# One vision-transformer layer on eight cores: pixel rows made on chip, row tables spread by TensorE, and GpSimd's remainders held back

## The chip, the cores and the metric

The kernel runs on all 8 cores of one Trainium2 chip; each core computes 8 of the 64 images and no core waits for another. The metric is the device time of one execution in microseconds, which is that of the slowest core. Engines: TensorE (PE, its weight loads PEld), VectorE (DVE), ScalarE (ACT), GpSimd (POOL) and SyncE (SP), which issues all DMAs.

## The reference, cut to what matters

```python
# tokens: each 16x16 patch of 3 channels is a row of 768 numbers, 36 patches an image
z = layernorm(patches) * ln1_g + ln1_b          # over 768
z = layernorm(z @ W_proj + b_proj) * ln2_g + ln2_b   # over 256
h = concat([cls_token, z]) + pos_emb             # (64, 37, 256)
# attention, 16 heads of 16, biases on q, k, v
h = layernorm(h + attention(h) @ Wo.T + bo)
# second layer: attention from W_qkv, and 8 experts, the top 2 by softmax gate
gate = softmax(h @ W_gate + b_gate); top_g, top_i = top_k(gate, 2)
h = layernorm(h + attention2(h) + sum(top_g * (h @ W_experts[top_i] + b_experts[top_i])))
```

All numbers are float32. The layer norms subtract the mean and multiply by the inverse root of variance plus 1e-5.

## The kernel before

A core's 8 images of 37 tokens (one class token and 36 patches) are 296 rows, in three image tiles t = 0, 1, 2 of 2, 3 and 3 images, that is 74, 111 and 111 rows. Nothing loops at run time: each engine's program is a list of calls written out by hand, in the order in which they stand at the end of its block, and semaphores join the engines. An engine works its list strictly in that order.

The first layer norm is folded into the projection. The columns of pixels, xT[t] (128 x 6 x rows, 768 pixels by rows), are multiplied by ln1_g (`first_gains` on VectorE for tile 0, L1055; `gains(1)` and `gains(2)` on ScalarE, L473) and then projected with wp, six matmuls a tile (`embed`, L579). In tile 0 two further columns hold ln1_g and ln1_b themselves, so that two rows of its product are the sums that the mean and the offset need. `sums_out` (L480) copies these two rows, `spread_sums` (L756) spreads them over 111 rows with a matmul against `sel`, `sums_rows` (L483) copies one, s_neg, and `constant_row` (L1062) adds b_proj to the other, crow. The mean and variance of each row of pixels come from a second copy of the pixels, xt, with pixels along the row (`pixel_stats`, L867, and `pixel_mean`). Then per tile: `less_mean` (L878), `projected` (L887), `projected_stats`, `projected_mean`, `centred` (L904), and `tokens` (L912), which adds `table` and gives h. The inverse roots are made on GpSimd, `inverse_root(norm, t)` (L275): two instructions, an addition L279 and a power L281.

The tokens are turned (`turn_tokens`, L601, line L596 of `turn`), copied by ScalarE (`turned_tokens`, L417) and projected to keys, values and queries (`project_in`, L610, matmul L620), in batches: batch 0 is tile 0 and batch 1 is tiles 1 and 2. `keys` (L382, L389) copies keys from PSUM. `spread_keys` (L921, L927) makes four masked copies of the keys, kz. `scores(unit)` (L649, matmul L662) has twelve units: three tiles, two halves of the heads, two layers; units 0 and 1 are tile 0, unit 2 is the first of tile 1. `less_max` (L944, L950 and L951) takes the maximum and subtracts it, `exps` the exponential, `turn_probs` (L668, L672) turns it, `outputs` (L678, L690) multiplies by the values in vbd, which `turn_values` (L635, L643) and `block_values` (L930) make. `pick` (L954) and `divide` (L969) select and divide, L964 to L979; `turn_outputs` and `project` follow, then `residual`, `normed`, `turn_normed`, `gates` and the second layer.

The experts' weights we are split in two parts for faster multiplication: ScalarE rounds them to we_hi (`round_experts`, L434, L440), GpSimd makes the remainder we_lo (`experts_rest`, L290, L294), eight pieces each. `round_experts(0)` and `(1)` stand in ScalarE's list ahead of `keys(1)`. GpSimd's `experts_rest` calls stand behind `residual_bias(2)` and ahead of `inverse_root(2, 0)`. The products of the experts (`experts`, L727, L739) close TensorE's list.

SyncE issues the loads in this order: cst, xT0, wp, xT1, xt0, rows, xT2, xt1, xt2, wa, bo, Wo, bg, be, wb, we. `rows` holds five tables spread over 112 rows on the host: positions, what is added, ln2_g, b_proj and bo.

TensorE begins with WARM = 5 matmuls on zeros (L748). `keep_up` (L750, L754) is another, into the bank PT, placed where TensorE waits. Through `take` TensorE waits for the reader of what a bank held.

## Time and profile before

| what | us |
|---|---|
| median of 3 runs (lowest to highest) | 110.14 (109.53 to 111.38) |
| the profiled execution | 110.07 |
| its slowest core's span (core 1) | 108.2 |
| the other cores' spans | 105.5 to 107.5 |
| busy time on the page's core (span 107.5): TensorE, its weight loads | 89.6, 71.3 |
| VectorE, ScalarE, GpSimd | 66.5, 44.1, 43.1 |
| loaded from HBM | 7.32 MB |

### The profile page before, as it was taken

To read this page: it belongs to the slowest core of one execution; us is meant where nothing else is said; L and a number is where in the kernel's file an instruction comes from. 1 tells how busy PE (TensorE), PEld (TensorE's weight loads), DVE (VectorE), ACT (ScalarE), POOL (GpSimd) and SP (SyncE) were. 2 spreads that over 40 slices of the span, in tenths; PEclk is the share of its full clock that TensorE was granted. 3 is DMA by queue.
4 is the path that set the end of the run, shared out by engine and by line. 5 is a ranking of instruction groups with operands and counts; after the bars stand their busy time and mean duration, and the time that the engine had idled before them with its cause. 6 is when DMAs were issued, how large, how long until landed. Compare 5 with 4: busy or idle time off the path is not lost.

```text
span 107.5 us, 1770 instructions; the slowest of 8 cores (105.5 to 108.2 us)
## 1 busy us (share of the span) xinstructions
PE 89.6 (83%) x547; PEld 71.3 (66%) x547; DVE 66.5 (62%) x173; ACT 44.1 (41%) x116; POOL 43.1 (40%) x80
## 2 busy tenths in 40 slices
PE   4938899729999964999887799999999999999600
PEld 3706476529978854998677565998987577688300
DVE  1300407986503797787969786555897797276941
ACT  0002934001447893464255633656474351441300
POOL 6900050578608999000026244200043905634640
PEclk9997599985557999999999999999999999999995
DMA  2999999997000000000000000000000000100101
GB/s 44 154 323 274 263 259 319 428 409 244 9 6 0 0 0 0 3 6 0 0 0 0 0 9 0 0 0 0 0 0 9 0 0 0 28 0 0 42 0 42
DMA packets 2696, 7.72 MB, mean 72 GB/s; under 512 B 448, under 2 KB 1248, under 8 KB 2560
## 3 DMA queue, kind: packets, MB, share of 16 engines
q1 hardware_dynamic: 2688, 7.62, 23.8%
q8 instruction: 4, 0.07, 0.2%
q14 instruction: 4, 0.03, 0.1%
HBM read 7.32 MB, written 0.30 MB: 71 GB/s over the span
## 4 chain that ended last, share of the span: by engine, by line
PE 59%; DMA 11%; DVE 11%; POOL 5%; SPq 4%; issue 3%; ACT 3%; POOLq 1%; DVEq 0%; ACTq 0%
PE ps L739 15%; PE ps L620 13%; DMA xt<-in_xt 11%; PE ps L662 9%; PE ps L690 7%; DVE kz L927 5%; PE ps L672 3%; PE ps L643 3%; PE ps L754 2%; PE ps L596 2%; PE ps L702 2%; PE ps L725 2%; POOL rstd L281 2%; SPq L224 2%; POOL side L323 1%
## 5 line engine op out<-in xcount | busy, mean ns | idle before, releaser
L662 PE MATMUL ps<-kz,qz 64*111 64x148 f32 (+1 forms) x128 | 11.6, 311 | 2.4 <-DVE prob L951 2.3
L588 PE MATMUL ps<-wp,xT 128*111 128x256 f32 (+1 forms) x36 | 10.0, 436 | 2.8 <-DMA wp<-in_wp 2.2
L294 POOL TENSOR_TENSOR we_lo<-we,we_hi 128x512 fp32r<-128x512 f32 x8 | 10.4, 1333 | 3.6 <-ACT we_hi L440 3.6
L662 PEld LDWEIGHTS ps<-kz,qz 64*111 64x111 f32 (+1 forms) x128 | 8.4, 170 | 4.6 <-DVE kz L927 2.5
L279 POOL TENSOR_SCALAR var_eps<-mv 111x1 f32<-111x1 f32 (+1 forms) x12 | 3.2, 270 | 19.8 <-DVE mv L987 13.6
L588 PEld LDWEIGHTS ps<-wp,xT 128*111 128x111 f32 (+1 forms) x36 | 6.7, 192 | 6.4 <-issue 4.6
L927 DVE TENSOR_SCALAR kz<-kT,cst 128x148 f32<-128x148 f32 (+1 forms) x16 | 8.4, 587 | 3.9 <-ACT kT L389 3.9
L620 PE MATMUL ps<-hT,wa 128*128 128x74 f32 (+1 forms) x48 | 10.7, 393 | 0.0
L620 PEld LDWEIGHTS ps<-hT,wa 128*128 128x128 f32 x48 | 10.1, 267 | 0.6 <-issue 0.4
L690 PE MATMUL ps<-vbd,pT 111*111 111x153 f32 (+3 forms) x72 | 10.0, 273 | 0.1
L690 PEld LDWEIGHTS ps<-vbd,pT 111*111 111x111 f32 (+1 forms) x72 | 9.0, 164 | 1.4 <-issue 0.6
L950 DVE TENSOR_REDUCE mx<-ps 111x8 f32<-111x296 f32 (+1 forms) x12 | 5.5, 459 | 6.2 <-PE ps L662 6.1
L872 DVE BATCH_NORM_STATS2 stat<-xt 111x6 f32<-111x384 f32 (+1 forms) x6 | 3.1, 550 | 10.2 <-DMA xt<-in_xt 10.2
L456 ACT ACTIVATE oall<-ps 111x408 f32<-111x408 f32 (+1 forms) x12 | 5.6, 471 | 8.0 <-PE ps L690 8.0
L739 PE MATMUL ps<-we_hi,tT_hi 128*111 128x512 f32 (+1 forms) x24 | 8.2, 424 | 0.0
L470 ACT ACTIVATE scaled<-ps,comb 111x256 f32<-111x256 f32 (+1 forms) x12 | 5.0, 469 | 6.9 <-PE ps L739 6.9
L409 ACT ACTIVATE prob<-prob 111x296 f32<-111x296 f32 (+1 forms) x12 | 5.4, 447 | 5.8 <-DVE prob L951 5.8
L620 PE MATMUL ps<-tT,wb 128*128 128x74 f32 (+1 forms) x48 | 7.6, 314 | 0.0
L739 PE MATMUL ps<-we_lo,tT_hi 128*111 128x512 f32 (+1 forms) x24 | 7.5, 394 | 0.0
L323 POOL TENSOR_TENSOR side<-scaled,side 111x256 f32<-111x256 f32 (+1 forms) x6 | 4.6, 759 | 7.3 <-ACT scaled L470 6.9
L739 PE MATMUL ps<-we_hi,tT_lo 128*111 128x512 f32 (+1 forms) x24 | 7.5, 393 | 0.0
L1025 DVE SCALAR_TENSOR_TENSOR acc<-ps,comb,acc 111x256 f32<-111x256 f32 (+1 forms) x12 | 5.8, 480 | 2.7 <-PE ps L739 2.4
(96 smaller groups left out, 175.4 us busy)
## 6 DMA issues: line engine op xcount, KB each, us to landing
we<-in_we SPq DMA_DIRECT2D x1, 2048.0 KB
wp<-in_wp SPq DMA_DIRECT2D x1, 768.0 KB, 6.3
wa<-in_wa SPq DMA_DIRECT2D x1, 768.0 KB, 13.5
wb<-in_wb SPq DMA_DIRECT2D x1, 768.0 KB, 12.9
xt<-in_xt SPq DMA_DIRECT2D x2, 336.0 KB, 11.7
xT<-in_xT SPq DMA_DIRECT2D x2, 333.0 KB, 9.2
rows<-in_rows SPq DMA_DIRECT2D x1, 448.0 KB, 10.3
xT<-in_xT SPq DMA_DIRECT2D x1, 294.0 KB, 3.2
```

What stands on the lines that cost most here:

```text
L294: pool.tensor_tensor(we_lo[:, i, cut], we[:, i, cut], we_hi[:, i, cut].bitcast(F32), ALU.subtract)._wait_ge(wehi_made, DC * pair + i + 1). ...
L323: pool.tensor_tensor(side[0:m, t, :], scaled[0:m, q, k, :], other, ALU.add)._wait_ge(scaled_made, 4 * t + 2 * q + k + 1).then_inc(side_mad ...
L409: act.activation(p8, p8, ACT.Exp, scale=float(HD) ** -0.5).then_inc(exp_made, 1)
L456: act.activation(oall[0:m, g % 2, c, 0:n * HC * VW], bank(O)[0:m, 0:n * HC * VW], ACT.Copy)._wait_ge(o_ps, unit + 1).then_inc(oev_made, 1)
L588: last = pe.matmul(bank(EMBED[t])[0:XW[t], 0:D], xT[t][:, f, :], wp[:, f, :], start=(f == 0), stop=(f == FC - 1))
L620: last = pe.matmul(bank(to)[:, c * (n1 - n0):(c + 1) * (n1 - n0)], w[:, i, j * D + c * P:j * D + (c + 1) * P], src[:, i, n0:n1], start=(i ...
L662: last = pe.matmul(bank(SCORES + r)[0:m, 0:KW], qz[GROUP * r:GROUP * (r + 1), c, q0:q0 + m], kz[GROUP * r:GROUP * (r + 1), c, IMAGE0[t] + ...
L690: last = pe.matmul(out[:, :, KB * b * VW:KB * b * VW + w], pT[:, unit % 2, b * m:(b + 1) * m], vbd[:, t, 0:n, v0:v0 + w], start=True, stop ...
L739: last = pe.matmul(bank(b)[0:m, :], x[:, i, n0:n0 + m], w[:, i, 2 * pair * D:2 * (pair + 1) * D], start=(k == 0), stop=(k == len(terms) - 1))
L927: dve.tensor_scalar(kz[:, :, i0:i1, j * S:(j + 1) * S], kT[:, :, n0:n1].rearrange("p c (i k) -> p c i k", k=S), cst[:, C_KM + j:C_KM + j + ...
L950: dve.tensor_reduce(m8, score_banks(m), AX.X, ALU.max)._wait_ge(s_ps, unit + 1).then_inc(max_made, 1)
L1025: dve.scalar_tensor_tensor(out=acc[0:m, t, :], in0=bank(EXPERT[1])[0:m, k * D:(k + 1) * D], scalar=comb[0:m, t, e:e + 1], in1=acc[0:m, t, ...
```

## The change

The rows of pixels are no longer loaded. `turn_pixels(t)` makes them on TensorE from the columns, six transposes a tile into two PSUM banks, and `pixel_stats(t)` reads them there; for the last tile ScalarE's `last_stats` makes mean and variance in two passes instead. The columns stay unscaled in tiles 1 and 2: ScalarE scales wp once into wpg. The five row tables become a small table `few` (48 rows), which TensorE spreads with `pick_row` matmuls (`spread_rows`), and ScalarE copies (`spread_out`); the b_proj row stays in PSUM and is accumulated upon. cst and xT0 are one transfer, `head`, and wp comes in two halves. VectorE's list takes the head tile by tile, GpSimd's has `inverse_root(1, 0)` ahead of `inverse_root(0, 2)`. TensorE's list has eight dummies at the start instead of five, three in the head (`wait_up`, into bank VX) in place of two `keep_up`, and five further `keep_up` after the first layer. ScalarE's first instruction is an exponential of one column. `experts_rest` waits until all eight masked key pieces of the first layer are made.

```diff
-WARM = 5
+WARM = 8
+FILL = 6
...
@@ -220,24 +229,14 @@
         @block.sync
         def _(sp):
-            def pixels_turned(t):
+            half = FC // 2
+            sp.dma_start(head[:, :], a["head"]).then_inc(in_head, 16)
+            sp.dma_start(few[:, :], a["few"]).then_inc(in_few, 16)
+            for k in range(2):
+                sp.dma_start(wp[:, k * half:(k + 1) * half, :], a["wp"][:, k * half:(k + 1) * half, :]).then_inc(in_wp[k], 16)
+            for t in range(1, TILES):
                 sp.dma_start(xT[t][:, :, :], a[f"xT{t}"]).then_inc(in_xT[t], 16)
-            def pixels(t):
-                sp.dma_start(xt[0:PADDED[t], t, :], a[f"xt{t}"]).then_inc(in_xt[t], 16)
-            sp.dma_start(cst[:, :], a["cst"]).then_inc(in_cst, 16)
-            pixels_turned(0)
-            sp.dma_start(wp[:, :, :], a["wp"]).then_inc(in_wp, 16)
-            pixels_turned(1)
-            pixels(0)
-            sp.dma_start(rows[:, 0:R_BO, :], a["rows"][:, 0:R_BO, :]).then_inc(in_rows, 16)
-            pixels_turned(2)
-            pixels(1)
-            pixels(2)
             sp.dma_start(wa[:, :, 0:3 * D], a["wa"][:, :, 0:3 * D]).then_inc(in_wa, 16)
-            sp.dma_start(rows[:, R_BO, :], a["rows"][:, R_BO, :]).then_inc(in_bo, 16)
             sp.dma_start(wa[:, :, 3 * D:], a["wa"][:, :, 3 * D:]).then_inc(in_wo, 16)
             sp.dma_start(bg_row[:, :], a["bg"]).then_inc(in_we, 16)
             sp.dma_start(be[:, :], a["be"]).then_inc(in_we, 16)
...
-                pool.tensor_tensor(table[:, :], rows[0:FULL, R_POS, :], rows[0:FULL, R_ADD, :], ALU.add)._wait_ge(in_rows, 16).then_inc(table_made, 1)
             variances = ((mv_made, mv, rstd_made, rstd), (mv2_made, mv2, rstd2_made, rstd2),
                          (mv3_made, mv3, rstd3_made, rstd3), (mv4_made, mv4, rstd4_made, rstd4))
...
+                if norm == 0 and t == TILES - 1:
+                    pool.tensor_scalar(var_eps[0:m, norm, t:t + 1], variance[0:m, t, 1:2], 1.0 / PIX, EPS, ALU.mult, ALU.add
+                                       )._wait_ge(square_made, 1).then_inc(eps_added[norm], 1)
+                else:
+                    pool.tensor_scalar(var_eps[0:m, norm, t:t + 1], variance[0:m, t, 1:2], EPS, 1.0, ALU.add, ALU.mult
+                                       )._wait_ge(made, t + 1).then_inc(eps_added[norm], 1)
                 pool.tensor_tensor(out[0:m, t:t + 1], var_eps[0:m, norm, t:t + 1], minus_half[0:m, :], ALU.pow)._wait_ge(eps_added[norm], t + 1).then_inc(signal, 1)
...
@@ -329,16 +329,16 @@
                 pool.tensor_tensor(side[0:m, t, :], side[0:m, t, :], osb[0:m, g % 2, :], ALU.add)._wait_ge(side_made, 3 * (t + 1)).then_inc(attended_made, 1)
-            make_table()
             inverse_root(0, 0)
             inverse_root(0, 1)
+            inverse_root(1, 0)
             inverse_root(0, 2)
-            inverse_root(1, 0)
             residual_bias(0)
             inverse_root(1, 1)
             inverse_root(1, 2)
             residual_bias(1)
             residual_bias(2)
+            pool.wait_ge(k_sb, len(BATCHES) * HG)
             experts_rest(0)
...
@@ -470,25 +470,41 @@
                     act.activation(scaled[0:m, q, k, :], bank(EXPERT[0])[0:m, k * D:(k + 1) * D], ACT.Copy,
                                    scale=comb[0:m, t, e:e + 1])._wait_ge(ex_ps, 4 * t + pair + 1).then_inc(scaled_made, 1)
-            def gains(t):
-                act.wait_ge(in_cst, 16)
-                act.wait_ge(in_xT[t], 16)
-                for f in range(FC):
-                    act.activation(xT[t][:, f, :], xT[t][:, f, :], ACT.Copy, scale=cst[:, C_G + f:C_G + f + 1]).then_inc(gains_made, 1)
+            def gained_weights(k):
+                for f in range(k * FC // 2, (k + 1) * FC // 2):
+                    act.activation(wpg[:, f, :], wp[:, f, :], ACT.Copy, scale=cst[:, C_G + f:C_G + f + 1]
+                                   )._wait_ge(in_wp[k], 16).then_inc(wpg_made, 1)
+            def spread_out():
+                act.activation(spread[:, :], bank(TURN)[0:FULL, 0:2 * D], ACT.Copy)._wait_ge(rows_ps, 1).then_inc(spread_sb, 1)
+                act.activation(bo_row[:, :], bank(KX)[0:FULL, 0:D], ACT.Copy)._wait_ge(rows_ps, 2).then_inc(spread_sb, 1)
             def sums_out():
-                act.activation(sums[GAIN_ROW:GAIN_ROW + 2, :], bank(EMBED[0])[GAIN_ROW:GAIN_ROW + 2, 0:D], ACT.Copy)._wait_ge(u_ps, 1).then_inc(sums_sb, 1)
-            def sums_rows():
-                act.activation(s_neg[:, :], bank(PT)[0:FULL, 0:D], ACT.Copy)._wait_ge(rows_ps, 1).then_inc(sneg_made, 1)
-                act.wait_ge(zeros_made, 3)
-            gains(1)
+                act.activation(sums[GAIN_ROW:X0, :], bank(EMBED[0])[GAIN_ROW:X0, 0:D], ACT.Copy)._wait_ge(u_ps, 1).then_inc(sums_sb, 1)
+            def sums_row():
+                act.activation(s_neg[:, :], bank(QX)[0:FULL, D:2 * D], ACT.Copy)._wait_ge(sums_ps, 1).then_inc(sneg_made, 1)
+            def last_stats():
+                t, m = TILES - 1, ROWS[TILES - 1]
+                src = ps[0:m, PIXELS[t][0] * BANK:(PIXELS[t][0] + 2) * BANK].rearrange("p (k w) -> p k w", w=BANK)[:, :, 0:PIX // 2]
+                act.activation(scratch[0:m, :, :], src, ACT.Copy, scale=1.0 / PIX, accum_out=mv[0:m, t, 0:1]
+                               )._wait_ge(x_ps, t + 1).then_inc(mean_made, 1)
+                act.activation(scratch[0:m, :, :], src, ACT.Square, scale=-1.0, bias=mv[0:m, t, 0:1], accum_out=mv[0:m, t, 1:2]
+                               )._wait_ge(mean_made, 1).then_inc(square_made, 1)
+            act.activation(spare[:, :], idle[:, 0:1], ACT.Exp)._wait_ge(idle_made, 1).then_inc(spare_made, 1)
+            act.wait_ge(in_head, 16)
+            spread_out()
+            gained_weights(0)
+            gained_weights(1)
             sums_out()
-            gains(2)
-            sums_rows()
+            sums_row()
+            act.wait_ge(zeros_made, 3)
+            last_stats()
             turned_tokens(0)
             keys(0)
             values(0)
...
@@ -576,16 +592,30 @@
                     pe.wait_ge(*held[b])
                 held[b] = (read, count)
+            def turn_pixels(t):
+                m = ROWS[t]
+                for b in PIXELS[t]:
+                    take(b, *((square_made, 1) if t == TILES - 1 else (stat_made, 2 * (t + 1))))
+                for f in range(FC):
+                    b = PIXELS[t][f // (FC // 2)]
+                    last = pe.transpose(bank(b)[0:m, f % (FC // 2) * P:(f % (FC // 2) + 1) * P], xT[t][:, f, 0:m], ident)
+                    if f == 0:
+                        last._wait_ge(in_head if t == 0 else in_xT[t], 16)
+                last.then_inc(x_ps, 1)
             def embed(t):
+                width, w = (X0, wp) if t == 0 else (ROWS[t], wpg)
+                take(EMBED[t], u_made, t + 1)
                 if t == 0:
                     pe.wait_ge(first_gains_made, 1)
-                    pe.wait_ge(in_wp, 16)
-                else:
-                    pe.wait_ge(gains_made, FC * t)
-                take(EMBED[t], u_made, t + 1)
+                elif t == 1:
+                    pe.wait_ge(wpg_made, FC)
                 for f in range(FC):
-                    last = pe.matmul(bank(EMBED[t])[0:XW[t], 0:D], xT[t][:, f, :], wp[:, f, :], start=(f == 0), stop=(f == FC - 1))
+                    last = pe.matmul(bank(EMBED[t])[0:width, 0:D], xT[t][:, f, :], w[:, f, :], start=(f == 0), stop=(f == FC - 1))
+                    if t == 0 and f % (FC // 2) == 0:
+                        last._wait_ge(in_wp[f // (FC // 2)], 16)
                 last.then_inc(u_ps, 1)
             def turn(src, t, ready, count, read, read_count, signal):
...
@@ -651,6 +681,8 @@
                 g, c = divmod(unit, 2)
                 t, n, m, n0 = shape_of(g)
                 fresh = c == 0 and t < 2
+                if unit == 0:
+                    pe.wait_ge(square_made, 1)
                 if fresh:
                     pe.wait_ge(q_sb, DC * (batch_with(g) + 1))
                 if fresh and unit > 0:
...
+            def pick_row(out, k, stop=True):
+                return pe.matmul(out, few[:, D + k * FULL:D + (k + 1) * FULL], few[:, 0:D], start=True, stop=stop)
+            def spread_rows():
+                take(TURN, spread_sb, 1)
+                take(KX, spread_sb, 2)
+                take(O, z_made, TILES)
+                pe.wait_ge(in_few, 16)
+                pick_row(bank(TURN)[0:FULL, 0:D], PICK_TABLE)
+                pick_row(bank(TURN)[0:FULL, D:2 * D], PICK_GAIN).then_inc(rows_ps, 1)
+                pick_row(bank(KX)[0:FULL, 0:D], PICK_BO).then_inc(rows_ps, 1)
+                pick_row(bank(O)[0:FULL, 0:D], PICK_BP, stop=False)
             def spread_sums():
                 pe.wait_ge(sel_made, 2)
-                take(PT, sneg_made, 1)
-                take(O, crow_made, 1)
-                pe.wait_ge(sums_sb, 1)
-                for j in range(2):
-                    last = pe.matmul(bank(PT + j)[0:FULL, 0:D], sel[GAIN_ROW:GAIN_ROW + 2, j, :], sums[GAIN_ROW:GAIN_ROW + 2, :],
-                                     start=True, stop=True)
-                last.then_inc(rows_ps, 1)
+                pe.matmul(bank(QX)[0:FULL, D:2 * D], sel[GAIN_ROW:X0, 0, :], sums[GAIN_ROW:X0, :], start=True, stop=True
+                          )._wait_ge(sums_sb, 1).then_inc(sums_ps, 1)
+                pe.matmul(bank(O)[0:FULL, 0:D], sel[GAIN_ROW:X0, 1, :], sums[GAIN_ROW:X0, :], start=False, stop=True
+                          ).then_inc(sums_ps, 1)
+            def wait_up(n):
+                for k in range(n):
+                    pe.matmul(bank(VX)[:, 0:IDLE], idle[:, 0:P], idle[:, :], start=True, stop=True)
+            turn_pixels(0)
+            spread_rows()
+            wait_up(2)
             embed(0)
+            wait_up(1)
+            spread_sums()
+            turn_pixels(1)
             embed(1)
-            spread_sums()
+            turn_pixels(2)
             embed(2)
-            keep_up()
-            keep_up()
             turn_tokens(0)
             keep_up()
             keys_in(0)
...
@@ -803,14 +855,18 @@
             turn_probs(4)
             project(0)
             outputs(4)
+            keep_up()
             turn_outputs(1)
             turn_probs(5)
             project(1)
             outputs(5)
+            keep_up()
             turn_normed(0)
+            keep_up()
             gates(0)
             keys_in(2)
             queries_in(2)
+            keep_up()
             keep_up()
             turn_normed(1)
             turn_outputs(2)
...
@@ -867,9 +923,8 @@
             def pixel_stats(t):
                 m = ROWS[t]
-                dve.wait_ge(in_xt[t], 16)
                 for k in range(2):
-                    dve.bn_stats(stat[0:m, t, k, :], xt[0:m, t, k * PIX // 2:(k + 1) * PIX // 2]).then_inc(stat_made, 1)
+                    dve.bn_stats(stat[0:m, t, k, :], bank(PIXELS[t][k])[0:m, 0:PIX // 2])._wait_ge(x_ps, t + 1).then_inc(stat_made, 1)
             def pixel_mean(t):
...
-                    dve.wait_ge(sneg_made, 1)
-                dve.wait_ge(mv_made, t + 1)
+                    dve.wait_ge(mv_made, 1)
+                    signal, count = sneg_made, 1
+                else:
+                    dve.wait_ge(*((mv_made, t + 1) if t < TILES - 1 else (mean_made, 1)))
+                    signal, count = u_ps, t + 1
                 dve.scalar_tensor_tensor(out=u[0:m, t, :], in0=s_neg[0:m, :], scalar=mv[0:m, t, 0:1],
-                                         in1=bank(EMBED[t])[0:m, 0:D], op0=ALU.mult, op1=ALU.add)._wait_ge(u_ps, t + 1).then_inc(u_made, 1)
+                                         in1=bank(EMBED[t])[0:m, 0:D], op0=ALU.mult, op1=ALU.add)._wait_ge(signal, count).then_inc(u_made, 1)
...
-                    dve.tensor_scalar(sel[GAIN_ROW:GAIN_ROW + 2, j, :],
-                                      cst[GAIN_ROW:GAIN_ROW + 2, C_ID + GAIN_ROW + j:C_ID + GAIN_ROW + j + 1].to_broadcast([2, FULL]),
+                    dve.tensor_scalar(sel[GAIN_ROW:X0, j, :],
+                                      cst[GAIN_ROW:X0, C_ID + GAIN_ROW + j:C_ID + GAIN_ROW + j + 1].to_broadcast([2, FULL]),
                                       sign, None, ALU.mult).then_inc(sel_made, 1)
             def first_gains():
                 m = ROWS[0]
-                dve.wait_ge(in_cst, 16)
                 dve.tensor_tensor(xT[0][:, :, 0:m], xT[0][:, :, 0:m], cst[:, C_G:C_G + FC].unsqueeze(2).to_broadcast([P, FC, m]),
-                                  ALU.mult)._wait_ge(in_xT[0], 16).then_inc(first_gains_made, 1)
-            def constant_row():
-                dve.wait_ge(rows_ps, 1)
-                dve.tensor_tensor(crow[:, :], bank(O)[0:FULL, 0:D], rows[0:FULL, R_BP, :], ALU.add)._wait_ge(in_rows, 16).then_inc(crow_made, 1)
+                                  ALU.mult)._wait_ge(x_ps, 1).then_inc(first_gains_made, 1)
             select_sums()
             first_gains()
             pixel_stats(0)
             pixel_mean(0)
+            less_mean(0)
+            projected(0)
+            projected_stats(0)
+            projected_mean(0)
+            centred(0)
             pixel_stats(1)
-            pixel_stats(2)
-            constant_row()
-            less_mean(0)
             pixel_mean(1)
-            projected(0)
-            pixel_mean(2)
+            tokens(0)
             less_mean(1)
-            projected_stats(0)
             projected(1)
-            projected_mean(0)
+            projected_stats(1)
+            projected_mean(1)
+            centred(1)
             less_mean(2)
-            centred(0)
-            projected_stats(1)
-            tokens(0)
+            tokens(1)
             projected(2)
-            projected_mean(1)
             projected_stats(2)
-            centred(1)
             projected_mean(2)
             centred(2)
-            tokens(1)
             tokens(2)
             spread_keys(0)
```

`pixel_stats` and the others not shown in full change only the names of what they read: table and gain2 are views of `spread`, and b_proj is read from bank O.

## Rows read from the trace of the kernel before

**Rows 1.** The core list: spans and mean granted clocks of three cores.

```profile
core 0: 105.5 us, clock 0.956
core 1: 108.2 us, clock 0.938
...
core 7: 107.5 us, clock 0.925
```

**Rows 2.** The chain of waits, core 1: start, us, what.

```profile
10.10 20.50 DMA we<-in_we
...
33.57 4.71 DVE kz L927 x4
...
39.29 1.13 PE ps L662 x12
```

**Rows 3.** Timeline of TensorE, core 0 (first row), then core 7: start, us.

```profile
39.81 1.01 PE L662 MATMUL ps<-kz,qz 64*111 64x148 f32 x12 [2.34 <-DVE prob L951]
...
23.48 0.51 PE L596 MATMUL ps<-cst,h 74*128 74x74 f32 x2 [2.60 <-DVE h L918]
...
24.73 3.53 PE L620 MATMUL ps<-hT,wa 128*128 128x74 f32 x16
...
41.71 1.01 PE L662 MATMUL ps<-kz,qz 64*111 64x148 f32 x12 [2.33 <-DVE prob L951]
```

**Rows 4.** Windows: busy, then granted clock; core 1 (first row), then core 7.

```profile
40.00:45.00 5.00, 5.00 (x33) 4.35 (x29) 1.96 (x4) 1.08 (x3) 1.85 (x2) 0.51 0.00 2
...
8.90:13.40 4.50, 4.13 (x12) 2.47 (x11) 1.22 (x3) 3.39 (x8) 0.00 (x0) 0.62 1.01 266
...
24.00:28.00 4.00, 4.00 (x18) 3.77 (x19) 3.14 (x9) 0.83 (x3) 3.30 (x7) 0.50 0.56 182
```

**Rows 5.** Timeline of VectorE, core 1, 5 to 24 us.

```profile
5.80 0.62 DVE L1059 TENSOR_TENSOR xT<-xT,cst 128x444 f32<-128x444 f32 x1 [1.84 <-DMA xT<-in_xT]
...
11.90 1.01 DVE L872 BATCH_NORM_STATS2 stat<-xt 74x6 f32<-74x384 f32 x2 [5.47 <-DMA xt<-in_xt]
...
19.25 0.47 DVE L884 SCALAR_TENSOR_TENSOR u<-s_neg,mv,ps 74x256 f32<-74x256 f32 x1
...
23.12 0.48 DVE L918 SCALAR_TENSOR_TENSOR h<-u,rstd,table 74x256 f32<-74x256 f32 x1 [0.43 <-POOL rstd L281]
```

**Rows 6.** Timeline of TensorE, core 1, to 33 us.

```profile
1.61 4.53 PE L748 MATMUL ps<-idle 128*128 128x256 f32 x10 [1.61 <-DVE idle L1045]
...
14.26 2.81 PE L588 MATMUL ps<-wp,xT 128*111 128x256 f32 x12 [0.81 <-ACT xT L478]
...
20.73 1.03 PE L754 MATMUL ps<-idle 128*128 128x256 f32 x4
23.66 0.35 PE L596 MATMUL ps<-cst,h 74*128 74x74 f32 x2 [1.91 <-DVE h L918]
...
24.39 2.01 PE L620 MATMUL ps<-hT,wa 128*128 128x74 f32 x16
...
28.61 0.73 PE L662 MATMUL ps<-kz,qz 64*74 64x148 f32 x8 [0.42 <-DVE kz L927]
```

**Rows 7.** Windows of line L927 alone: VectorE busy (instructions), clock, DMA, GB/s.

```profile
33.00:39.00 6.00, 4.71 (x4) 1.00 0.00 0
68.00:76.00 8.00, 1.53 (x4) 1.00 0.00 0
```

**Rows 8.** The page: what DMA moved in 40 slices of 2.7 us.

```profile
GB/s 44 154 323 274 263 259 319 428 409 244 9 6 0 0 0 0 3 6 0 0 0 0 0 9 0 0 0 0 0 0 9 0 0 0 28 0 0 42 0 42
```

**Rows 9.** Timeline of core 1, 36 to 48 us.

```profile
36.75 1.51 ACT L402 ACTIVATE v<-ps,cst 128x666 f32<-128x666 f32 x2
...
46.70 0.95 PE L643 MATMUL ps<-cst,v 128*111 128x128 f32 x6
```

**Rows 10.** Groups by line and shape, core 1: busy, mean ns, idle before.

```profile
L281 POOL TENSOR_TENSOR rstd<-var_eps,minus_half 111x1 f32<-111x1 f32 x8 | 4.7, 588 | 0.7
```

98 lines of the change are left out of this document (54 added, 44 removed).

## The prediction

> **What bounds the kernel now.** I read the core list first, then the chain of waits, then the timelines of the first 42 us, then the clock in windows. The profiled execution took 110.07 us, of which the slowest core's span is 108.2 [rows 1]; 1.87 us lie around it, and it stands at the median of the runs shown (110.14). All sums below are on the core of 108.2 unless another is named.
>
> The chain [rows 2] has three parts (the rounding and the maximum are in it, at 30.69 and 38.28, between the rows shown). First the queue's issues and the landing of the expert weights at 30.6. Then ScalarE rounds four pieces of them ahead of the keys' copy (L440), VectorE makes the second batch's masked keys in 4.71 us (L927), one maximum and one subtraction follow, and `scores(2)` starts at 39.29. From there the chain is TensorE with short detours to 100.4, then a fixed tail of ScalarE, GpSimd and VectorE. The third part is the same on every core if the clock is full: from the start of `scores(2)` to the span's end core 0 takes 105.5 - 39.81 = 65.7 us and core 7 107.5 - 41.71 = 65.8 [rows 1, 3]. Core 1 takes 68.9, since its granted clock is 0.51 from 40 to 45, behind 2.87 us without a matmul [rows 3, 4]. So what is to be forecast is when `scores(2)` starts, and how much half clock (1.2 instead of 2.4 GHz) the slowest core has.
>
> Ahead of `scores(2)` three things are late together. Pixels arrive twice, as columns and as rows: the row copies feed VectorE's statistics at 11.90, 16.63 and 17.99, each behind a wait, the first of 5.47 us [rows 5]. The first image tile's projection gets its correction row only after the second tile's projection, so the first tokens are at 23.12. TensorE has nothing to do from 6.1 to 8.9 and for 1.91 us before 23.66 [rows 6], and the cores answer with half clock: core 7 has 0.62 from 8.9 to 13.4 and 0.50 from 24 to 28, where sixteen projections take 3.53 us that core 1 does at full clock in 2.01 [rows 3, 4, 6]. Last, the four key instructions take 4.71 us beside GpSimd's subtractions and 1.53 without them, the same four shapes [rows 7].
>
> **DMA.** Removed: three row copies (240, 336, 336 KB) and the tables (448 and 112), 1472 KB; added: a small table of 48 x 700 numbers, 131 KB. Constants and first columns become one transfer of 386 KB; before, these two were in at 5.80 when VectorE used them [rows 5], and I take the same. The projection weights come in halves, behind 131 KB more: from the 768 KB that took 5.8 to 8.9 that is 0.5 us, so the second half is in at 9.5. Columns 2 and 3 follow (666 KB at the same 250 KB per us) by 12.2. The 1341 KB that are gone lay ahead of the attention and expert weights; at 250 to 330 (the page's GB/s in the slices of 5 to 19 us are 259 to 323, later up to 428 [rows 8]) these land 4 to 5.4 us sooner, the experts at about 26 instead of 30.6. From the sum below ScalarE asks for them at 28.8. That part of the chain is off it, and four issues fewer on SyncE's queue cost nothing.
>
> **The head, step by step, at full clock.** Eight dummies: the first five end at 6.14 (0.9 us each, the lower level's pace, though the granted clock reads 1.00 there), three more at the 0.5 us of a later one [rows 6] end at 7.5. The pixels are in by then. Six transposes: six others on 128 columns take 0.95 by their row [rows 9] and 0.69 where the chain counts them back to back; I take 0.8: 8.3. Four row-spreading matmuls of 256 columns at 2.81/6 = 0.47 [rows 6]: 10.2. Two dummies: 11.1. `embed(0)`, 2.8: 13.9. Behind it stands `wait_up(1)`, which hides under ScalarE's `sums_out` (0.38 and about 0.1 of signal): 14.4. `spread_sums` 1.1, and after its first half ScalarE's `sums_row` 0.4: 15.4. On VectorE the first tile then runs alone, five steps that took 0.47, 0.48, 0.42, 0.17 and 0.47 (the first at 19.25 [rows 5], the others in the same timeline), with gaps 2.1: 17.5. There `pixel_stats(1)` and its mean (1.02 + 0.20) come before `tokens(0)`: 18.8. From PSUM instead of SBUF they could cost less or more; the subtraction from PSUM (0.43) and the one from SBUF (0.48) differ by 0.05, so between -0.2 and +0.3 for the six, taken as 0. GpSimd has `inverse_root(0, 1)` ahead of `inverse_root(1, 0)`, two pairs of 0.2 to 0.5 and 0.55 to 0.59 [rows 10], 1.1 and 0.85: 20.8; `tokens(0)` ends at 21.3.
>
> The second tile: VectorE's five steps and `less_mean(2)` end at 23.8. TensorE meanwhile does six transposes, `embed(1)`, six transposes: 15.5 + 0.8 + 2.8 + 0.8 = 19.9, and then `embed(2)` to 22.7. ScalarE spreads rows (0.6 and 0.4) and scales wp in six pieces of 128x256 between 10 and 13.9, where it has nothing else (the columns scaled before took twelve at 0.3). Its new `last_stats` are two passes over 768 columns. The trace has none; a copy of 666 columns takes 0.75 to 0.81 [rows 9] and reading an accumulator 0.19, so 1.1 each, bounds 0.8 and 1.3: done at 22.1. If the square needs a table of its own, two more loads of 1.28 (the one that the trace shows) go on top; Copy, Identity and Exp share one now, and I take none. Queued on GpSimd: `inverse_root(0, 2)` to 23.2, `residual_bias(0)` 0.9 to 24.1, and only then `inverse_root(1, 1)` to 24.9. `tokens(1)` ends at 25.5, the third tile's four steps at 27.1, its root at 27.4, `tokens(2)` at 28.0, the first four key pieces (0.91 in all) at 28.9. So `scores(0)` starts at 29.0, against 28.61 in core 1 [rows 6] (31.52 in core 7): the head alone gives nothing where the clock was full, since VectorE and GpSimd, not DMA, end it.
>
> **To scores(2).** Scores 0.7, sixteen projections 3.2, scores 0.7, probabilities 0.35, eight projections 1.6, value transposes 0.6, from core 1's full-clock timeline, which begins with [rows 6]: 36.1. The keys are no longer in front of it: rounding ends at 31.3, the keys' copy at 32.2, four key pieces with GpSimd held back at 1.53 instead of 4.71, 33.8, and maximum and subtraction 0.95: 34.7. Held back, GpSimd's eight subtractions (10.45 us from 31.39) end at about 44.5; they are next needed by the experts at 63, and GpSimd's next work is at 55.27, so the delay itself is covered. If that cover failed it would be 1.3 us for each instruction that the experts wait for.
>
> **Dummies after the first layer.** Five of 0.48. One stands before `turn_outputs(1)` and one before `gates(0)`, where TensorE idles 0.8 and 0.65 anyway; one before `turn_normed(0)`, of which 0.2 shows; of the two in front of `turn_normed(1)` one is new, followed by the 0.54 wait for L431, which it pushes along: 0.4. Bounds 0 and 2.4, sum 0.6.
>
> **The sum.** 36.1 + 65.7 + 0.6, and 0.3 for the selecting and dividing steps (L964 to L979) that now run beside the subtractions (bounds 0 and 3.2): 102.7 for a core at full clock. The slowest of eight will not be one. Idle spots that are left lie between 25 and 29, in my sum 0.4, 1.1 and 0.6 us. A stretch like core 7's from 8.9 to 13.4 at 0.62 costs 4.5 x 0.38 = 1.7 if TensorE is the bound; I take 1.2, as a part falls on waits: 103.9. With 1.87 around it: **105.8 us**, against 110.07.
>
> **Rivals.** (B) The clock falls in the thin stretch at 25 to 29 and is half through the projections. For it: core 7's fall behind a gap of 2.60 us [rows 3]; against it: core 1 had a gap of 1.91 and none there [rows 6]. Now nothing hides it, as the long keys did. Six to seven us at half cost 3.0 to 3.5: 102.7 + 3.1 + 1.87 = 107.7. (C) The gaps are so short that no core falls: 104.6, and 103 if `last_stats` and GpSimd's order cost a little less. (D) The hold-back doesn't do what it says: the same subtractions meet VectorE's selecting and dividing instead. For it: an SBUF instruction of VectorE takes over three times as long beside them; against: most of VectorE's work until 44 reads PSUM, where maximum and subtraction took 0.45 and 0.47 beside them as elsewhere. The 3.2 us saved come back in part: 107.5 to 109. The Trainium skill ("SBUF — State Buffer", Who interferes with whom) says that a VectorE instruction with two SBUF inputs also contends with a GpSimd one that reads SBUF, and that the one that started first blocks the other; by it this rival is real for L966 and the division. (E) Slower: the head, now 15 us of TensorE work between 7.5 and 22.7 where before it was 10, runs at half clock. In 7.9 us of that work lies the way to the correction row, and all of it is before the first token transposes, so those would start at 37.8 and the end be near 118. It decides from about 13 us of half-clock work on (6.5 us lost is 112.3); against it, `embed(1)` ran at full clock behind 4.5 us of unbroken matmuls at 14.26 [rows 6], and here the work is unbroken from 1.6 on. The skill ("TensorE: Matmul & The Clock Gate", Part 4: PE-mode transpose) says that transposes don't engage the full clock as matmuls do; by it the 18 pixel transposes cover nothing. No row here separates them from the matmuls around them.
>
> **Chances.** Forecast 0.50, B 0.22, C 0.15, D 0.08, E 0.05. A measurement tells about 2% from no change: 107.9 and 112.3. Faster by over 2%: nearly all of the forecast, half of B and D, C: 0.78. Within 2%: 0.17. Slower: E, 0.05. The range holds C's 103.0 below and D's 108.8 above.
>
> **What would show it.** Right: `tokens(0)` ends near 21, `tokens(2)` near 28, `scores(0)` near 29, four key pieces in 1.5 to 1.8 us, experts landed before ScalarE rounds them, `scores(2)` near 36, 66 to 67 us from there to the end. Wrong: key pieces over 3 us (D); a granted clock of 0.5 inside 8 to 22 (E) or for over 5 us after 25 (B); `scores(2)` after 39 with the clock full, which would mean that VectorE and GpSimd's queue in the head was costed too low.

## The result and the profile after

The kernel after takes 106.57 us (median of 4 runs, 106.54 to 106.60), the kernel before, in the same comparison, 110.03 (109.53 to 111.38). The ratio is 0.970, with a 95% interval from 0.964 to 0.977. The forecast was 105.8 in a range from 103.0 to 108.8: right in sign, 0.8 us too low. The profiled execution took 106.58 us; 1.58 us of it lie around the slowest core's span of 105.0. An execution over 1.5% above the fastest of its kernel, or one in which four cores lag behind the other four at a lower clock, counts as slow; ratios and intervals here are of the other executions, medians and ranges of all.

The core list of the kernel after falls into two groups that the one of before did not have, [rows 1]:

```profile
core 1: 103.7 us, clock 0.982
core 2: 105.0 us, clock 0.964
...
core 6: 103.0 us, clock 0.979
core 7: 105.0 us, clock 0.965
```

Cores 2, 5 and 7 all end at 105.0, at clocks of 0.963 to 0.965; the others end between 103.0 and 103.8. A core that "fell" had the lower level, 1.2 GHz, for some us behind 27 us, as the windows below show; one that "kept the clock" had not. Core 7 stands for the slowest and core 1 for those that kept the clock (1, 3, 4 and 6).

**The head.** Timeline of TensorE, core 7 (start, us, what, idle time before it and its releaser), against [rows 6]:

```profile
1.61 5.59 PE L780 MATMUL ps<-idle 128*128 128x256 f32 x16 [1.61 <-DVE idle L1101]
7.04 0.82 PE L602 MATMUL ps<-head 128*74 128x128 f32 x6
7.79 1.98 PE L789 MATMUL ps<-few 48*111 48x256 f32 x8
9.70 1.13 PE L813 MATMUL ps<-idle 128*128 128x256 f32 x4
10.67 2.75 PE L616 MATMUL ps<-wp,head 128*98 128x256 f32 x12
...
27.45 0.41 PE L626 MATMUL ps<-head,h 111*128 111x111 f32 x2 [1.35 <-DVE h L974]
28.28 0.73 PE L694 MATMUL ps<-kz,qz 64*74 64x148 f32 x8 [0.42 <-DVE kz L983]
28.94 4.95 PE L650 MATMUL ps<-hT,wa 128*128 128x222 f32 x16
33.83 0.73 PE L694 MATMUL ps<-kz,qz 64*74 64x148 f32 x8
...
36.91 1.01 PE L694 MATMUL ps<-kz,qz 64*111 64x148 f32 x12
```

And the same engine on core 1:

```profile
1.60 6.71 PE L780 MATMUL ps<-idle 128*128 128x256 f32 x16 [1.60 <-DVE idle L1101]
8.14 0.82 PE L602 MATMUL ps<-head 128*74 128x128 f32 x6
...
29.39 0.73 PE L694 MATMUL ps<-kz,qz 64*74 64x148 f32 x8 [0.42 <-DVE kz L983]
30.05 3.27 PE L650 MATMUL ps<-hT,wa 128*128 128x222 f32 x16
...
36.33 1.01 PE L694 MATMUL ps<-kz,qz 64*111 64x148 f32 x12
```

Two things are to be seen. First, the eight dummies take 5.59 us on one core and 6.71 on the other (5.2 to 6.7 over all cores), and all that follows is shifted by just that: the token transposes of the third tile stand 1.1 us apart. Second, the core that was late by 1.1 us at 29.39 is early by 0.6 at `scores(2)`: sixteen projections took 4.95 us on core 7 and 3.27 on core 1. The windows (busy time and count of each engine, then the granted clock), first of core 1, then of core 7, say why; they answer to [rows 4]:

```profile
28.00:32.00 4.00, 3.02 (x20) 2.62 (x21) 2.26 (x7) 2.58 (x6) 1.56 (x2) 1.00 0.01 2
...
8.00:22.00 14.00, 13.96 (x70) 10.70 (x69) 6.41 (x16) 6.07 (x15) 3.00 (x9) 1.00 0.99 306
24.00:28.00 4.00, 2.51 (x20) 1.91 (x18) 3.18 (x10) 1.67 (x6) 2.24 (x4) 1.00 0.01 2
28.00:32.00 4.00, 3.72 (x17) 3.29 (x18) 1.15 (x4) 2.40 (x6) 0.81 (x1) 0.67 0.00 0
```

TensorE is busy for 13.96 of 14 us in the head and has the full clock there. From 8 to 27 us the granted clock is 1.00 on all eight cores, where before it was 0.78 to 0.94. Then cores 0, 2, 5 and 7 drop to the lower level inside 27 to 33.

**Keys, and what took their place.** Timeline of VectorE, core 7, then core 1; GpSimd of core 7 behind them, against [rows 5, 7]:

```profile
20.30 0.48 DVE L974 SCALAR_TENSOR_TENSOR h<-u,rstd,spread 74x256 f32<-74x256 f32 x1 [1.85 <-POOL rstd L281]
...
32.75 1.53 DVE L983 TENSOR_SCALAR kz<-kT,head 128x444 f32<-128x444 f32 x4 [2.73 <-ACT kT L389]
...
42.09 1.15 DVE L1020 TENSOR_SCALAR oraw<-oall,head 74x272 f32<-74x272 f32 x1 [0.40 <-ACT oall L456]
43.28 1.39 DVE L1022 SCALAR_TENSOR_TENSOR oraw<-oall,head,oraw 74x272 f32<-74x272 f32 x1
...
41.51 0.41 DVE L1020 TENSOR_SCALAR oraw<-oall,head 74x272 f32<-74x272 f32 x1 [0.40 <-ACT oall L456]
41.95 1.39 DVE L1022 SCALAR_TENSOR_TENSOR oraw<-oall,head,oraw 74x272 f32<-74x272 f32 x1
```

```profile
34.43 9.94 POOL L294 TENSOR_TENSOR we_lo<-we,we_hi 128x512 fp32r<-128x512 f32 x8 [5.62 <-DVE kz L983]
```

The four key pieces take 1.53 us instead of 4.71. But the subtractions now run from 34.43 to 44.4, and the two selecting steps of `pick` (L1020 and L1022, L964 and L966 of the kernel before) meet them: on cores 2, 5 and 7 both, on the others only the second. Core 0 fell to half clock too, but its first selecting step came a little sooner and took 0.36, and it ended at 103.8. So the slowest cores are those where both things came together.

**DMA.** The page's slices of what DMA moved (2.6 us each), against [rows 8], and its chain that ended last:

```profile
GB/s 24 259 220 237 303 327 319 331 250 0 3 0 0 0 0 9 0 0 0 0 0 6 0 3 0 0 0 6 0 0 0 0 3 0 29 0 6 43 0 43
...
PE 76%; DVE 9%; POOL 5%; ACT 3%; issue 3%; POOLq 1%
```

The loads end in the ninth slice, by 23.6 us, and there is no DMA in the chain any more, where [rows 2] began with one.

**Where the time came from.** The slowest core went from 108.2 to 105.0, by 3.2 us. The start of `scores(2)` moved from 39.29 to 36.91, 2.4 us. From there to the end it was 68.9 us before, with 5 us at half clock in it [rows 4], and is 68.1 now. Against a core that kept its clock before, 65.7 [rows 3], that is 2.4 us more, which the experiments divide up. Core 1 of before had its half clock behind `scores(2)` and had come to it early; most others had it ahead. Core by core the change shows its two sides more clearly: `scores(2)` starts 3.0 to 5.0 us sooner on every one of the eight, and from there to the end they take 67.3 to 68.3 us, where before six took 65.6 to 65.8, core 6 took 67.3 and core 1 68.9.

### The profile page after: what moved, and what is told of

It reads as the page before. It is cut to its first block, busy times and chain, and to the rows that moved or that the text cites. A ratio compares the mean times of both kernels' runs of the same rounds, so it can differ in the third digit from the quotient of the medians.

```text
span 105.0 us, 1843 instructions; the slowest of 8 cores (103.0 to 105.0 us)
## 1 busy us (share of the span) xinstructions
PE 92.6 (88%) x589; PEld 74.3 (71%) x589; DVE 64.2 (61%) x169; ACT 46.0 (44%) x117; POOL 40.3 (38%) x79
## 4 chain that ended last, share of the span: by engine, by line
PE 76%; DVE 9%; POOL 5%; ACT 3%; issue 3%; POOLq 1%
PE ps L771 15%; PE ps L650 13%; PE ps L694 9%; PE ps L722 7%; PE ps L780 5%; PE ps L616 5%; PE ps L704 3%; PE ps L734 3%; PE ps L673 3%; PE ps L786 2%; PE ps L602 2%; PE ps L789 2%; PE ps L757 2%; POOL rstd L281 2%; PE ps L813 1%
## 5 line engine op out<-in xcount | busy, mean ns | idle before, releaser
L294 POOL TENSOR_TENSOR we_lo<-we,we_hi 128x512 fp32r<-128x512 f32 x8 | 9.9, 1283 | 5.6 <-DVE kz L983 5.6
L694 PE MATMUL ps<-kz,qz 64*111 64x148 f32 (+1 forms) x128 | 11.0, 301 | 0.9 <-DVE prob L1007 0.5
L279 POOL TENSOR_SCALAR var_eps<-mv 111x1 f32<-111x1 f32 (+1 forms) x11 | 2.5, 223 | 24.1 <-DVE mv L931 11.9
L650 PE MATMUL ps<-hT,wa 128*128 128x74 f32 (+1 forms) x48 | 9.9, 361 | 0.2 <-DVE u L942 0.2
L650 PEld LDWEIGHTS ps<-hT,wa 128*128 128x128 f32 x48 | 8.6, 218 | 1.1 <-issue 0.5
L983 DVE TENSOR_SCALAR kz<-kT,head 128x148 f32<-128x148 f32 (+1 forms) x16 | 4.9, 369 | 4.8 <-ACT kT L389 4.8
L415 ACT ACTIVATE pT<-ps 111x333 f32<-111x333 f32 (+1 forms) x12 | 5.0, 417 | 5.0 <-PE ps L704 5.0
L995 DVE TENSOR_TENSOR vbd<-ps,head 111x512 f32<-111x512 f32 (+1 forms) x10 | 5.4, 576 | 2.9 <-PE ps L673 2.9
L650 PEld LDWEIGHTS ps<-tT,wb 128*128 128x128 f32 x48 | 7.2, 191 | 0.0
```

The lines of the kernel that those rows point to most:

```text
L294: pool.tensor_tensor(we_lo[:, i, cut], we[:, i, cut], we_hi[:, i, cut].bitcast(F32), ALU.subtract)._wait_ge(wehi_made, DC * pair + i + 1). ...
L650: last = pe.matmul(bank(to)[:, c * (n1 - n0):(c + 1) * (n1 - n0)], w[:, i, j * D + c * P:j * D + (c + 1) * P], src[:, i, n0:n1], start=(i ...
L694: last = pe.matmul(bank(SCORES + r)[0:m, 0:KW], qz[GROUP * r:GROUP * (r + 1), c, q0:q0 + m], kz[GROUP * r:GROUP * (r + 1), c, IMAGE0[t] + ...
L995: dve.tensor_tensor(vbd[:, t, i0:i0 + w, :].rearrange("p i (h v) -> p i h v", v=VW)[:, :, :, 0:HD], bank((QX, KX)[k])[0:FULL, 0:w * D].rea ...
```

## The experiments

The first four kernels ran on one chip, the next four on a second, the last four on a third; each ratio is against the kernel before on the same chip (medians 110.09, 110.52 and 109.69 us).

**The kernel after, once more.**

> The changed kernel again, to stand beside the others on the same chip. Every theory: 106.5 to 106.7 us. If the cores that start at full clock early are the ones that fall to half clock at 28 us only by chance, the set of cores with a fall is another one than in the first profile (0, 2, 5, 7), with the slowest core still at 105.0.

Measured: 106.62 us (106.54 to 106.69), ratio 0.971 (0.963 to 0.978). Now cores 0, 1, 4, 5 and 7 fell to half clock behind 28 us, another set than in the first profile, and the slowest are again at 105.0 and 105.1. Which cores fall changes; that some do, and where, does not.

**The new head without the hold-back.**

```diff
-            pool.wait_ge(k_sb, len(BATCHES) * HG)
             experts_rest(0)
```

> GpSimd's wait for the key pieces is taken out of the changed kernel. Theory (the hold-back frees the keys, but moves half of the cost onto the first selection): four key pieces take 4.7 us again instead of 1.53, scores(2) starts 1.5 to 2.0 us later (38.4 instead of 36.4 to 36.9), the first selection is back at 0.36 and 0.50, which returns 0.9 to 1.7; together 107.0 to 107.6 us. The prediction's sizes (1.8 at the keys, 0.3 at the selection): 108.1. Rival, the hold-back does nothing in sum: 106.6.

Measured: 106.74 us (106.59 to 106.82), ratio 0.972 (0.965 to 0.980). VectorE's key pieces on core 3, which kept its clock, and on core 0, which did not:

```profile
32.13 5.40 DVE L982 TENSOR_SCALAR kz<-kT,head 128x444 f32<-128x444 f32 x4 [1.55 <-ACT kT L388]
...
32.76 2.53 DVE L982 TENSOR_SCALAR kz<-kT,head 128x444 f32<-128x444 f32 x4 [2.59 <-ACT kT L388]
```

On cores 3, 4 and 6 the pieces take 5.40 us and `scores(2)` starts at 38.4 to 38.6; these are the slowest, 104.7 to 105.1. On the cores at half clock the keys come later, GpSimd has by then run out of rounded pieces, and 2.0 to 2.65 us are enough: they end at 103.0 to 103.9. In all of them the selecting steps take 0.36 and 0.50. So my expectation of 107.0 or more fell: the hold-back makes the keys short and the selection long, and exchanges the cores that are slowest. In the sum it is worth 0.1 us beside this head, which is within the spread of the runs.

**The hold-back alone, in the kernel before.**

```diff
+            pool.wait_ge(k_sb, len(BATCHES) * HG)
             experts_rest(0)
```

> The kernel before with GpSimd's wait for the key pieces and nothing else of the change. Theory: the key pieces fall from 4.7 to 1.5 us, scores(2) comes as soon as TensorE has done the value transposes (0.9 to 2.7 us sooner by core), and the first selection pays 0.9 to 1.7: 108.3 to 109.0 us, so a third to a half of the gain. Rival, all of the gain is the hold-back and the new head is worth nothing: 106.6. Rival, the hold-back is worth nothing: 110.0.

Measured: 107.94 us (106.78 to 110.23, 5 runs). Alone it is worth about 2 us in the median, more than I expected, though its runs spread widely. Its key pieces take 1.53 us on every core. TensorE on core 1 here:

```profile
27.56 0.73 PE L663 MATMUL ps<-kz,qz 64*74 64x148 f32 x8 [0.42 <-DVE kz L928]
...
34.51 1.01 PE L663 MATMUL ps<-kz,qz 64*111 64x148 f32 x12
```

The old head, where the clock is full from 15 us on (cores 1, 2, 5 and 7), brings `scores(0)` at 27.6 to 28.7, sooner than the new one's 27.9 to 29.4. But cores 3, 4 and 6 are at half clock between 24 and 33, core 0 in the head, and these end at 103.6 to 105.9 where the four others end at 101.3 to 102.2. With its eight dummies and the two ahead of `embed(0)` the new head isn't a shorter way. It is one on which TensorE hardly rests up to 22 us, and its gain is that no core is left far behind: the four runs of the kernel after differ by 0.06 us, the five of this kernel by 3.5. What in the new head keeps the clock up is shown only in part: without the two dummies, or with five at the start, it still read 1.00 from 8 to 22 us on all eight cores, so these do not do it alone. The pixel transposes and VectorE's new order weren't tried apart.

**The last remainder behind the tokens'.** GpSimd's fourth pair of subtractions is moved behind the last token remainder.

```diff
             experts_rest(2)
-            experts_rest(3)
...
             tokens_rest(2)
+            experts_rest(3)
```

> The changed kernel with the last two of GpSimd's eight subtractions moved behind the third tile's remainder, to about 66 us. Theory (they block the first selection): the selection takes 0.36 and 0.50 instead of up to 1.15 and 1.39, scores(5) starts 0.9 to 1.7 us sooner, and the slowest core ends so much sooner: 105.0 to 105.6 us. Rival, the 68 us from scores(2) on have another cause (the value copies, the new dummies): 106.4 to 106.7. Risk: the moved pieces meet the second layer's key pieces at 68.3, up to 1 us back.

Measured: 105.42 us (104.77 to 105.47), ratio 0.958 (0.950 to 0.966), as expected. VectorE on core 0:

```profile
40.89 0.41 DVE L1020 TENSOR_SCALAR oraw<-oall,head 74x272 f32<-74x272 f32 x1 [0.40 <-ACT oall L456]
41.34 0.50 DVE L1022 SCALAR_TENSOR_TENSOR oraw<-oall,head,oraw 74x272 f32<-74x272 f32 x1
```

From `scores(2)` to `scores(5)` it takes 8.6 us here on every core. In the kernel after it takes 9.5 on core 1 and 10.2 on core 7. That is the price of the subtractions beside the selection: 0.9 and 1.6 us (1.4 to 1.9 over all cores on which both steps meet them). Of it 0.8 us reach the end on cores that kept the clock and 1.1 to 1.8 on cores that fell, comparing cores with `scores(0)` at the same instant. The risk named came in part: the moved pieces meet the second layer's key pieces, which take 2.07 us here instead of 1.53, but TensorE waits for nothing there.

**More dummies in the thin stretch.**

```diff
             queries_in(0)
             keep_up()
+            keep_up()
+            keep_up()
             turn_tokens(2)
+            keep_up()
             scores(0)
```

> Adds three dummies where TensorE idles around the third tile's tokens: two more ahead of its token transposes, one ahead of the first scores. Theory (the half-clock stretch at 27 to 33 that some cores show comes from that idle spot, and costs the cores that show it about 1.6 us): no core has a granted clock near 0.5 between 27 and 33, all cores end near the span of the full-clock ones (103 to 103.8), and the time is 105.1 to 105.6 us. But with all cores at full clock until scores(2) the slowest are then those whose division meets the subtractions, so the gain is bounded by 103.7. Rival (the fall is not tied to this spot, or the dummies push the first scores by as much as they save): 106.3 to 106.9, with the fall still on some cores, or scores(0) 0.5 later on all.

Measured: 105.02 us (104.91 to 105.14), ratio 0.953 (0.949 to 0.958). The window of core 7:

```profile
28.00:32.00 4.00, 4.00 (x28) 3.53 (x30) 1.78 (x5) 3.19 (x8) 0.40 (x1) 1.00 0.00 0
```

No core falls in the profiled execution. Core 7 starts `scores(0)` at 27.87, so the dummies push nothing, and `scores(2)` at 34.81, 6.9 us behind it instead of 8.6. Spans are 102.2 to 103.6. This is the fastest kernel of the study whose runs also agree within 0.25 us.

**No dummies behind the first layer.** The `keep_up()` that the change put between `outputs(4)` and `turn_normed(1)` are taken out again. They are four: the prediction, the expectation here and the account of the change say five, but the diff of the change adds four, and this one removes four.

```diff
             outputs(4)
-            keep_up()
             turn_outputs(1)
...
             outputs(5)
-            keep_up()
             turn_normed(0)
-            keep_up()
             gates(0)
             keys_in(2)
             queries_in(2)
             keep_up()
-            keep_up()
```

> Takes away the five dummies that the change put behind the first layer. Theory (they cost what of them shows, about 0.5 us between scores(5) and the end, and protect nothing): 106.0 to 106.3 us, from scores(5) to the end 0.3 to 0.6 shorter on every core, granted clock 1.00 behind 50 us as with them. Rival (they hold the clock up): at least one core shows a clock of 0.5 to 0.7 in some 4 us behind 50, and the time is 107 or more.

Measured: 105.67 us (105.65 to 105.69), ratio 0.959 (0.954 to 0.965). The kernel after, core 1, and this one, core 0:

```profile
45.82 1.01 PE L694 MATMUL ps<-kz,qz 64*111 64x148 f32 x12 [0.53 <-DVE prob L1007]
...
52.78 0.43 PE L743 MATMUL ps<-head,tT 128*74 128x8 f32 x4
...
57.00 0.73 PE L694 MATMUL ps<-kz,qz 64*74 64x148 f32 x8
```

```profile
45.89 1.01 PE L694 MATMUL ps<-kz,qz 64*111 64x148 f32 x12 [0.53 <-DVE prob L1003]
...
52.31 0.43 PE L743 MATMUL ps<-head,tT 128*74 128x8 f32 x4 [0.66 <-ACT tT L431]
...
56.10 0.73 PE L694 MATMUL ps<-kz,qz 64*74 64x148 f32 x8
```

From `scores(5)` to the second layer's `scores` it takes 10.2 us here and 11.2 in the kernel after. Up to `gates(0)` (L743) 0.5 us of the difference is there; the other 0.4 comes with the dummy ahead of `turn_normed(1)`. The granted clock is 1.00 from 50 to 95 us on every core, with them and without. So the four cost 1.0 us, where 0.3 to 0.6 was expected, and protect nothing.

**The bytes put back.** 1344 KB of loads into a tile that nobody reads, ahead of wa.

```diff
+            sp.dma_start(dead[:, :, 0:3 * D], a["wb"]).then_inc(in_dead, 16)
+            sp.dma_start(dead[:, :, 3 * D:5 * D + D // 4], a["wb"][:, :, 0:2 * D + D // 4]).then_inc(in_dead, 16)
             sp.dma_start(wa[:, :, 0:3 * D], ...
```

> Puts the bytes back that the change took out of the queue: 1344 KB of loads that nobody reads, ahead of the attention weights. Theory (the DMA cut has cover: ScalarE asks for the experts' weights at 28.2 and they would now land at about 29 to 30): 106.6 to 107.2, with the rounding starting 1 to 2 us later and scores(2) unchanged or up to 0.5 later. Rival (the cut in bytes is what moved scores(2) forward): wa and the experts land 4 to 5 us later, ScalarE's key copies wait behind the rounding, scores(2) starts 2 us later and the time is 108 to 109.

Measured: 106.63 us (106.56 to 107.57), ratio 0.968 (0.964 to 0.972). The page's slices of this kernel, and ScalarE's rounding on core 7:

```profile
GB/s 35 271 208 273 327 319 263 343 349 306 103 0 0 0 0 9 0 0 0 0 0 0 6 3 0 0 0 0 6 0 0 0 3 0 29 0 6 43 0 43
```

```profile
28.95 0.36 ACT L424 ACTIVATE hT<-ps 128x222 f32<-128x222 f32 x1 [1.70 <-PE ps L631]
29.20 2.18 ACT L445 ACTIVATE we_hi<-we 128x512 fp32r<-128x512 f32 x4
```

The loads last two slices longer, to about 27 us, and still end before ScalarE wants the experts' weights; the rounding waits for nothing. So 1.3 MB less ahead of the attention weights is worth nothing in time here. The bytes were put back in one piece behind the pixels, though; what the row copies between the columns cost in the kernel before, where VectorE waited for them, no run here shows.

**A shorter way to the first projection.** The two dummies between the row tables and `embed(0)` go.

```diff
             spread_rows()
-            wait_up(2)
             embed(0)
```

> Takes away the two dummies between spread_rows and embed(0). Theory (the head's first tile runs on TensorE's time, so the way to tokens(0) gets 1.0 us shorter): embed(0) starts at 9.7, tokens(0) at 19.3 to 19.8, and as VectorE and GpSimd work the tiles one behind another scores(0) starts 0.7 to 1.0 sooner: 105.6 to 105.9. Rival (VectorE's first-tile work and its statistics of the second tile end the head in any case, or the clock falls without the two): scores(0) less than 0.3 sooner and 106.4 to 106.8, or a half-clock stretch inside 9 to 22 and 108.

Measured: ratio 0.948 (0.937 to 0.959), which rests on two executions, of 104.05 and 104.78 us; the other two took 107.26, the profiled one, and 113.6. For equal dummies at the start (5.22 us on core 3 here, 5.21 on core 0 of the kernel after) `scores(0)` is at 27.01 instead of 27.91: the head got 0.9 us shorter, as expected. Six cores kept their clock and end at 101.2 to 102.0. Cores 1 and 4 fell and end at 105.7 and 104.2. The way is shorter, but the time varies far more than that of the kernel after, though the granted clock was 1.00 from 8 to 22 us here as well.

**Five dummies instead of eight at the start.**

```diff
-WARM = 8
+WARM = 5
```

> Five dummies at the start instead of eight. The eight take 5.2 to 6.7 us, another time on each core, and the pixels are in at about 4.4, so the first transposes wait for dummies and not for data. Theory (TensorE's time orders the head): the first transposes start at about 6.1, and at the pace that the clock gives there everything up to scores(0) comes 1.2 to 1.5 us sooner, whichever core one takes: 105.2 to 105.6 us, if half clock at 27 to 33 takes no more than in the kernel after. Rival (projection weights, the scaled weights or VectorE end the head; or the work that replaces the dummies doesn't bring the full clock): scores(0) less than 0.5 sooner and 106.3 to 106.8, or a granted clock of 0.5 inside 8 to 20 and over 107.

Measured: 106.53 us (105.46 to 106.75, 5 runs). The pixels' transposes start at 5.3 to 6.0, `scores(0)` at 26.5 to 28.1, 1.35 us sooner than in the kernel after, and the six cores that keep the clock end at 100.8 to 101.9. Cores 0 and 4 fall and end at 103.4 and 104.0: from `scores(0)` to `scores(2)` they need 8.4 and 8.6 us, the others 6.9, so the fall costs 1.5 to 1.7 us again. The 1.35 us show on every core in the head, and in the time only as far as the cores that fall allow: the slowest core ends 1.0 us sooner than in the kernel after in the profiled execution (105.53 us), and not at all in the median.

**GpSimd's order in the head.**

```diff
             inverse_root(0, 0)
-            inverse_root(0, 1)
             inverse_root(1, 0)
+            inverse_root(0, 1)
+            inverse_root(1, 1)
             inverse_root(0, 2)
-            residual_bias(0)
-            inverse_root(1, 1)
             inverse_root(1, 2)
+            residual_bias(0)
             residual_bias(1)
```

> GpSimd's list in the head in the order in which its inputs come: inverse_root(1, 0) ahead of (0, 1), (1, 1) ahead of (0, 2), and the three residual biases last. Theory (VectorE's tokens(0) waits 1.85 us for GpSimd's queue and everything that VectorE does for the second and third tile stands behind it): tokens(0) 1.5 to 1.8 sooner, tokens(2) 1.2 to 1.7 sooner, the idle 1.35 us of TensorE ahead of the third tile's transposes gone, with it the fall to half clock on every core, scores(0) about 1.3 sooner: slowest span 103 or below, 104.3 to 105.0 us. Rival (TensorE's own work up to the token transposes ends at the same time, and the key pieces or the scores' banks are late next): tokens sooner, scores(0) less than 0.5 sooner, 106.0 to 106.5.

Measured: 106.49 us (106.47 to 106.51), ratio 0.977 (0.964 to 0.989). The tokens do come sooner, and it is given back at once. Core 3, whose dummies took 5.31 us; VectorE, GpSimd, TensorE:

```profile
18.07 0.43 DVE L974 SCALAR_TENSOR_TENSOR h<-u,rstd,spread 74x256 f32<-74x256 f32 x1
...
24.82 0.99 DVE L974 SCALAR_TENSOR_TENSOR h<-u,rstd,spread 111x256 f32<-111x256 f32 x1 [0.72 <-POOL rstd L281]
25.74 2.15 DVE L983 TENSOR_SCALAR kz<-kT,head 128x148 f32<-128x148 f32 x4
```

```profile
24.76 2.41 POOL L288 TENSOR_TENSOR hb<-h,bo_row 74x256 f32<-74x256 f32 x3
```

```profile
25.87 0.41 PE L626 MATMUL ps<-head,h 111*128 111x111 f32 x2 [0.43 <-DVE h L974]
27.94 0.73 PE L694 MATMUL ps<-kz,qz 64*74 64x148 f32 x8 [1.66 <-DVE kz L983]
```

The wait of 1.85 us for the first tile's root is gone, and TensorE's idle time before the third tile's transposes shrank from 1.35 to 0.43. But the three residual biases, which I had moved to the end, now run beside the first four key pieces, and these take 2.15 us instead of 0.91. The idle spot has moved 2 us back, to `scores(0)`, which starts where it did. It is the subtractions' trouble a second time, made by my own edit.

**Four edits together, and five.** GpSimd's order, the late remainder, without the four dummies behind the first layer, without the two ahead of `embed(0)`; then the same with five dummies at the start.

> Four edits together: GpSimd's order in the head, its last remainder behind the token remainders, no dummies behind the first layer, no two dummies ahead of embed(0). Theory (they add up: 1.3 and the half clock's 1.6 on the slowest, 0.9 at the division, 0.9 for the five dummies, 0.9 for the two): spans of 99.5 to 101, 101.3 to 102.8 us. Rival (they overlap, or a head that runs sooner meets the expert weights' landing or loses its clock): 103 to 104.5.

> The same with five dummies at the start. Theory (as in the run with this edit alone): 1.2 to 1.4 below the one with eight, 100.0 to 101.5 us. Rival: embed(0) waits for its weights (they land near 6.9 us) or ScalarE's scaled weights end the head: within 0.4 of the one with eight.

Measured: 105.62 us (105.50 to 105.97), ratio 0.970 (0.951 to 0.988), and 103.96 us (103.30 to 104.30), ratio 0.951 (0.938 to 0.965). They do not add up. In the first, five cores end at 100.2 to 100.8, as the sum said, cores 0 and 5, with all sixteen projections at half clock, at 104, and core 2, which fell for a shorter time, at 102.6. In the second seven cores fall, and the one that doesn't ends at 99.2; the second's median is 1.7 us below the first's, a little more than the 1.2 to 1.4 expected. Both carry the faulty order of the residual biases. A kernel with the late remainder, the three dummies in the thin stretch and without the four behind the first layer wasn't run.

## Why the prediction came out as it did

| step | predicted | core 7 | core 1 |
|---|---|---|---|
| first transposes end | 8.3 | 7.9 | 9.0 |
| `spread_rows` ends | 10.2 | 9.8 | 10.9 |
| `embed(0)` ends | 13.9 | 13.4 | 14.5 |
| `tokens(0)` ends | 21.3 | 20.8 | 21.9 |
| `tokens(2)` ends | 28.0 | 27.4 | 28.5 |
| `scores(0)` starts | 29.0 | 28.3 | 29.4 |
| four key pieces take | 1.53 | 1.53 | 1.53 |
| `scores(2)` starts | 36.1 | 36.9 | 36.3 |
| from there to the end | 66.6 | 68.1 | 67.4 |

**The head** held in every step within 0.7 us, and between the two cores it lies in the middle. That it gives nothing where the clock was full is shown by the run of the hold-back alone. One term was wrong in a way that cancelled: the dummies were costed at fixed durations, to end at 7.5, while their total differs by 1.5 us from core to core; they ended at 7.2 on core 7 and at 8.3 on core 1, and all behind them took 21.1 us on both instead of 21.5. `last_stats` was costed at 1.1 a pass and took 1.00 and 1.09, and the square loaded no table: ScalarE's timeline has one load, at 1.06 us.

**DMA** went off the path, as said, and the bytes put back show that what lay ahead of the attention weights is not where the gain came from. The experts' weights landed by 23.6 us, not at 26; nothing hung on it.

**The keys and the hold-back.** The 1.53 us came out exactly. What was mis-sized is what they collide with next: 0.3 us taken, within 0 and 3.2, against 0.9 on the cores at full clock and 1.6 on the slowest. I had put a collision of this size in as rival D, with a small chance; it was in truth a term of the forecast. The Trainium skill ("SBUF — State Buffer", Who interferes with whom) says that a VectorE instruction with two SBUF inputs contends with a GpSimd one that reads SBUF, and that the first to start blocks the other. For L1022, which reads two tiles, the trace agrees: 1.39 us beside the subtractions and 0.50 without. The one with a single large input, L1020, took 0.41 on core 1 and 1.15 on core 7 beside them, so there the instant decided.

**The dummies behind the first layer** cost 1.0 us and not 0.6. The prediction said five of them and took 2.4 us as the upper bound; it then listed four places, and four there are, so the bound should have been 1.9. Its 0.4 for the last came as said (0.4). The first three were given 0.2 together and cost 0.5: the idle time of 0.8 us behind `turn_outputs(1)`, on which I had counted, is 0.26 in the run without them.

**The clock.** For the slowest of eight I took 1.2 us, from the head's idle spots and a row of [rows 4]. What came was rival B, in part: a fall out of just the thin stretch named, 25 to 29, that lay on the projections, but for 3.4 us and not six to seven, and at a cost of 1.7 us and not 3.1. Rival E didn't come: the granted clock was 1.00 from 8 to 22 us on every core, the eighteen pixel transposes included. The Trainium skill ("TensorE: Matmul & The Clock Gate", Part 4: PE-mode transpose) says that a transpose "doesn't count as PE-busy the same way" for the full clock; no run here sets the transposes apart from the matmuls between them.

**The sum.** 102.7 for a core at full clock was forecast, and 103.0 to 103.7 came, with `scores(2)` at 35.7 to 36.4 where 36.1 was forecast. Two terms behind it missed: +0.4 (dummies) and +0.6 (selection); together they show with 0.8 (67.4 from `scores(2)` to the end where 66.6 was forecast). The forecast of 105.8 lies 0.8 us under the measured 106.6 because these two were too small, less 0.3 that came back around the span (1.58 us, 1.87 forecast). The slowest core ends 1.3 us after core 1, where 1.2 was forecast, but only half of that stands at `scores(2)` (36.91 against 36.33); the rest is the selection's longer wait. That the 1.2 fits is luck: a fall costs 1.7 us at `scores(2)`, but it came on cores that were ahead, core 7 by 1.1 us of core 1.

## What to carry to other kernels

Holding GpSimd's work back did not remove the collision here, it moved it; before holding an engine's work back, list every instruction of the other engine that reads and writes SBUF in the new place and give each a price. Where eight cores run and the slowest counts, a head without idle spots can be worth more than a shorter one, and here a dummy was worth its place only where the granted clock showed a fall: three in the right place gave 1.6 us (106.63 with the bytes put back, 105.02 with the dummies, on one chip), four in the wrong one cost 1.0. An experiment that undoes one part should be read core by core, since here two parts each gave 2 to 3.4 us alone and 3.5 together.

## What was not expected of the hardware

**The fall is tied to a place in time as much as to the idle spot.** In the kernel after (two runs) and the four variants with the same work on TensorE up to `scores(0)` (without the hold-back, the late remainder, without the four dummies behind the first layer, with the bytes put back) the idle spot of 1.35 us is the same on every core. Of their 48 profiled cores, 23 fell: all those whose `scores(0)` started between 27.78 and 28.56. The 25 that started at 28.68 or later kept the full clock. In the two kernels with a head shorter by 0.9 and 1.35 us the twelve cores that started between 26.5 and 27.74 kept it as well, and the four between 27.71 and 28.52 fell. In the kernel without the two dummies those that fell were the ones whose first dummies took longest, 6.3 and 6.7 us; in the kernel after these lengths kept the clock. So it is not the pace of the first dummies by itself that goes with the fall but where in time the idle spot lies, and a core with nearly the same work can be spared by being earlier or later by less than a microsecond. Where the stretch was filled with dummies, cores at 27.87 to 28.46 kept the clock too. What sets the bounds wasn't tried and stays open; with all edits together, seven cores fell with `scores(0)` at 26.0 to 27.0, with an idle spot of 1.66 us right ahead of it, and the eighth, at 26.32 behind the same spot, did not.

**The first dummies' pace isn't in the granted clock.** It reads 1.00 from the start, while the first matmuls take 0.9 us each, twice what they take later, and when the pace doubles differs by core: eight dummies last 5.2 to 6.7 us. In both profiled runs of the kernel after this goes with which cores fall: the nine with 5.2 to 5.8 us did, the seven with 6.0 to 6.7 didn't.
